# A graph layer on one core: the tail's split in halves of 1024 columns, its items in fewer row tiles, and rows of x requested at other places

**Profile.** How to read it: one execution, slowest core, us unless ns; L and a number is a source line. 1 busy time by engine, 2 the same in 40 slices (tenths; PEclk the granted TensorE clock), 3 DMA queues, 4 the chain that set the end, 5 groups by cost and what they waited for, 6 DMA issues and landing times.

```text
span 3145.8 us, 27962 instructions
## 1 busy us (share of the span) xinstructions
PE 2710.7 (86%) x10280; PEld 1730.8 (55%) x10280; DVE 2190.5 (70%) x1113; ACT 1256.9 (40%) x1871; POOL 1008.9 (32%) x726
## 2 busy tenths in 40 slices
PE   0246799999999998989999999999998788887766
PEld 0123344544444444656777777777776466665554
DVE  7889988670210001999999999999999465665544
ACT  1111100000100001455667666667665365555544
POOL 0000000000000000004555555555554488887543
PEclk9667899999999999899999999999999899999988
DMA  9999999886788884002333333333333887877765
GB/s 404 422 421 422 422 418 397 325 303 238 263 292 294 294 294 149 1 4 84 109 115 107 120 113 106 116 112 114 104 111 107 309 312 293 301 292 284 272 217 188
DMA packets 154168, 727.29 MB, mean 231 GB/s; under 512 B 20624, under 2 KB 21008, under 8 KB 83376
## 3 DMA queue, kind: packets, MB, share of 16 engines
q1 hardware_dynamic: 139392, 687.93, 58.5%
q0 software_dynamic: 12944, 33.18, 3.1%
q10 hardware_dynamic: 1696, 4.39, 0.4%
HBM read 712.77 MB, written 12.58 MB: 231 GB/s over the span
## 4 chain that ended last, share of the span: by engine, by line
PE 32%; POOL 12%; issue 4%; DMA 3%; ACT 2%; DVE 2%; SPq 0%; ACTq 0%; POOLq 0%; DVEq 0%
POOL nbr L648 10%; PE zz L973 7%; PE zz L974 6%; PE zz L975 6%; PE ab L951 3%; PE zz L968 3%; PE ab L952 3%; PE ab L953 3%; DVE tL L828 1%; DMA nbr<-hs_dram,I 1%; ACT tH L511 1%; DMA xr<-x_in 1%; PE zz L1003 1%; POOL xr L639 1%; POOL itL L585 1%
## 5 line engine op out<-in xcount | busy, mean ns | idle before, releaser
L446 ACT ACTIVATE v<-zz 128x1024 f32<-128x1024 f32 x512 | 524.4, 1026 | 434.2 <-PE zz L975 392.9
L585 POOL TENSOR_TENSOR itL<-ringS,itH 128x512 fp32r<-128x512 f32 x384 | 494.0, 1294 | 366.6 <-ACT itH L453 364.9
L770 DVE MAX8 top<-v 128x8 f32<-128x8192 f32 x64 | 555.8, 8685 | 20.9 <-ACT v L446 20.9
L828 DVE TENSOR_TENSOR tL<-ringT,tH 128x2048 fp32r<-128x2048 f32 x150 | 352.4, 2352 | 295.0 <-ACT tH L511 295.0
L776 DVE FIND_INDEX8 idx<-top,v 128x8 uint32<-128x8192 f32 x64 | 555.9, 8685 | 0.0
L648 POOL DMA_INDIRECT nbr<-hs_dram,I x256 | 445.4, 1740 | 89.3 <-issue 78.5
L928 PE MATMUL ab<-v 128*128 128x512 f32 x1088 | 472.0, 592 | 0.0
L973 PE MATMUL zz<-zTH 128*128 128x512 f32 x1024 | 438.2, 428 | 0.0
L974 PE MATMUL zz<-zTL,zTH 128*128 128x512 f32 x1024 | 408.3, 399 | 0.0
L975 PE MATMUL zz<-zTH,zTL 128*128 128x512 f32 x1024 | 407.0, 397 | 0.0
L879 PE MATMUL ab<-ring,v 128*128 128x512 f32 x608 | 279.2, 619 | 117.8 <-DMA ring<-adj_in 60.1
(11 more groups left out here) (121 smaller groups left out, 2946.2 us busy)
## 6 DMA issues: line engine op xcount, KB each, us to landing
v<-adj_in SPq DMA_DIRECT2D x264, 1024.0 KB, 4.9
ringT<-adj_in SPq DMA_DIRECT2D x160, 1024.0 KB, 5.5
ring<-adj_in SPq DMA_DIRECT2D x128, 1024.0 KB, 13.7
ringS<-adj_in SPq DMA_DIRECT2D x384, 256.0 KB, 3.0
v<-x_in ACTq DMA_DIRECT2D x8, 512.0 KB, 8.2
h_dram<-v POOLq DMA_DIRECT2D x8, 512.0 KB, 8.2
nbr<-hs_dram,I POOLq DMA_INDIRECT x256, 5.6
xr<-x_in SPq DMA_DIRECT2D x16, 256.0 KB, 5.2
```

What stands on the lines that cost most here:

```text
L446: act.activation(v[:, (t % 2) * N + p * ZP:(t % 2) * N + (p + 1) * ZP], zz[(t * NP + p) % 3][:, :], ACT.Copy).then_inc(v_copied, 1)
L585: pool.tensor_tensor(itL[:, i % HL], ringS[:, i % RS], itH[:, i % HL].bitcast(F32), ALU.subtract).then_inc(lo_ready, 1)
L770: dve.max(top8[:, t % BLK], v[:, (t % 2) * N:(t % 2 + 1) * N]).then_inc(maxed, 1)
L828: dve.tensor_tensor(tL[:, tn % 2], ringT[:, tn % RT], tH[:, tn % 2].bitcast(F32), ALU.subtract).then_inc(tl_ready, 1)
```

**Timings so far.**

- Median of three runs: 3143.44 us
- Profiled execution: its own time, its span: 3147.75 us, 3145.8 us
- Search, 1300 to 2400 us: busy TensorE, VectorE: 1070.46 us (4862 matmuls), 1066.47 us
- Last two search results of VectorE (MAX8, FIND_INDEX8): 8.69 us each, ending at 2447.5 us
- Tail, 2600 to 2700 us: busy TensorE, VectorE, ScalarE, GpSimd: 81.41, 60.94, 60.68, 86.69 us
- The same, 3000 to 3050 of 50 us: 36.20, 24.17, 22.61, 25.64 us
- DMA share, granted clock, 2600 to 2700 us: 0.80, 0.97
- DMA share, granted clock, 3000 to 3050 us: 0.67, 0.88
- ScalarE high part of a tile (128 x 2048), mean: 1.911 us
- First gather, last gather (issued): 2469.95 us, 3096.3 us

**Task.**

```
h   = relu(layernorm(x))
z   = leaky_relu(lap_mul(adj, h) @ W1 + b1, 0.1)   # lap_mul(A, h) = d * (A @ (d * h)), d = rowsum(A) ** -0.5
d2  = sq[:, None] + sq[None, :] - 2 * (z @ z.T)    # sq = row sums of z * z
S   = exp(-sqrt(max(d2, 0) + 1e-10) / 2), only the four largest of each row kept
out = x + lap_mul(S + adj, h) @ W2 + b2
```

**Change tried.** The low and high parts of a tail tile are made and multiplied in two halves of 1024 columns, with four buffers of half the size instead of two. SKIP goes from 13 to 25: the last item lies in row tile 61, not 63. The rows of x for the first four groups are requested together after tile 8, and those of group g + 4 eleven tiles after group g has closed.

```diff
-SKIP = 13
+SKIP = 25
...
-        tH = sb("tH", [P, 2, TW], F32R, tail)
-        tL = sb("tL", [P, 2, TW], F32R, tail)
+        tH = sb("tH", [P, 4, HW], F32R, tail)      # HW = TW // 2
+        tL = sb("tL", [P, 4, HW], F32R, tail)
... SyncE, in the loop over tn
-                        sp.wait_ge(th_ready, tn - RT - NATIVE + 1)
-                        sp.wait_ge(tl_ready, tn - RT - NATIVE + 1)
+                        sp.wait_ge(th_ready, 2 * (tn - RT - NATIVE) + 2)
+                        sp.wait_ge(tl_ready, 2 * (tn - RT - NATIVE) + 2)
...
-                if tn % OWN == 8:
-                    g = tn // OWN
-                    if g == 0:
-                        sp.wait_ge(top_found, T)
-                    if g >= 4:
-                        sp.wait_ge(o_made, g - 3)
-                    sp.dma_start(xr[:, g % 4], x[:, g * JT:(g + 1) * JT]).then_inc(xr_loaded[g % 4], 16)
+                if tn == 8:
+                    sp.wait_ge(top_found, T)
+                    for g in range(4):
+                        load_x4(g)
+                for g in closed_at(tn - 11):
+                    if g + 4 < C:
+                        sp.wait_ge(o_made, g + 1)
+                        load_x4(g + 4)
... ScalarE
-            def high_tile(tn):
-                act.wait_ge(t_loaded[tn % RT], 16 * (tn // RT) + 16)
-                if tn >= NATIVE + 2:
-                    act.wait_ge(tile_done, tn - 1)
-                act.activation(tH[:, tn % 2], ringT[:, tn % RT], ACT.Copy).then_inc(th_ready, 1)
+            def high_half(tn, h):
+                hn = 2 * (tn - NATIVE) + h
+                if hn >= 4:
+                    act.wait_ge(half_done, hn - 3)
+                act.activation(tH[:, hn % 4], ringT[:, tn % RT, h * HW:(h + 1) * HW], ACT.Copy).then_inc(th_ready, 1)
... VectorE
-            def low_tile(tn):
-                dve.wait_ge(th_ready, tn - NATIVE + 1)
-                if tn >= NATIVE + 2:
-                    dve.wait_ge(tile_done, tn - 1)
-                dve.tensor_tensor(tL[:, tn % 2], ringT[:, tn % RT], tH[:, tn % 2].bitcast(F32),
-                                  ALU.subtract).then_inc(tl_ready, 1)
+            def low_half(tn, h):
+                hn = 2 * (tn - NATIVE) + h
+                dve.wait_ge(th_ready, hn + 1)
+                if hn >= 4:
+                    dve.wait_ge(half_done, hn - 3)
+                dve.tensor_tensor(tL[:, hn % 4], ringT[:, tn % RT, h * HW:(h + 1) * HW],
+                                  tH[:, hn % 4].bitcast(F32), ALU.subtract).then_inc(tl_ready, 1)
... TensorE, in tail_tile
-                    pe.matmul(dst, ownH[:, u], tH[:, tn % 2, cols], start=u == 0, stop=False)
-                    pe.matmul(dst, ownH[:, u], tL[:, tn % 2, cols], start=False, stop=False)
-                    last = pe.matmul(dst, ownL[:, u], tH[:, tn % 2, cols], start=False, stop=end)
-                last.then_inc(tile_done, 1)
+                    hn = 2 * (tn - NATIVE) + r // 2
+                    if r % 2 == 0:
+                        pe.wait_ge(tl_ready, hn + 1)
+                    cols = slice(r % 2 * W, (r % 2 + 1) * W)
+                    pe.matmul(dst, ownH[:, u], tH[:, hn % 4, cols], start=u == 0, stop=False)
+                    pe.matmul(dst, ownH[:, u], tL[:, hn % 4, cols], start=False, stop=False)
+                    last = pe.matmul(dst, ownL[:, u], tH[:, hn % 4, cols], start=False, stop=end)
+                    if r % 2:
+                        last.then_inc(half_done, 1)
```

More of the change, by code:

```diff
@@ L46, in gnn_kernel @@
     TW = JT * W
+    HW = TW // 2
     ZP = 2 * W
@@ L202, in gnn_kernel @@
         tl_ready = sem("tl_ready")
-        tile_done = sem("tile_done")
+        whole_done = sem("whole_done")
+        half_done = sem("half_done")
         w2_loaded = sem("w2_loaded")
@@ L319, in store, with load_x4 @@
                              ot[:, g % 4]).then_inc(out_stored[g % 4], 16)
+            def load_x4(g):
+                sp.dma_start(xr[:, g % 4], x[:, g * JT:(g + 1) * JT]).then_inc(xr_loaded[g % 4], 16)
             sp.wait_ge(zz_ready, T * NP)
@@ L324, in _ @@
                     if tn - RT < NATIVE:
-                        sp.wait_ge(tile_done, tn - RT + 1)
+                        sp.wait_ge(whole_done, tn - RT + 1)
                     else:
-                        sp.wait_ge(th_ready, tn - RT - NATIVE + 1)
-                        sp.wait_ge(tl_ready, tn - RT - NATIVE + 1)
+                        sp.wait_ge(th_ready, 2 * (tn - RT - NATIVE) + 2)
+                        sp.wait_ge(tl_ready, 2 * (tn - RT - NATIVE) + 2)
                 sp.dma_start(ringT[:, tn % RT], at[tn // OWN, 2 * EARLY + tn % OWN].rearrange("p r w -> p (r w)")
                              ).then_inc(t_loaded[tn % RT], 16)
-                if tn % OWN == 8:
-                    g = tn // OWN
-                    if g == 0:
-                        sp.wait_ge(top_found, T)
-                    if g >= 4:
-                        sp.wait_ge(o_made, g - 3)
-                    sp.dma_start(xr[:, g % 4], x[:, g * JT:(g + 1) * JT]).then_inc(xr_loaded[g % 4], 16)
+                if tn == 8:
[6 more added lines that the diff above has]
+                        load_x4(g + 4)
                 for g in closed_at(tn - 13):
@@ L531, in _ @@
             for tn in range(NATIVE, TAIL):
-                high_tile(tn)
+                act.wait_ge(t_loaded[tn % RT], 16 * (tn // RT) + 16)
+                high_half(tn, 0)
+                high_half(tn, 1)
                 for t in nbrs_at(tn):
@@ L822, in low_rows @@
                                   ALU.subtract).then_inc(ownl_ready, 1)
-            def low_tile(tn):
-                dve.wait_ge(th_ready, tn - NATIVE + 1)
-                if tn >= NATIVE + 2:
-                    dve.wait_ge(tile_done, tn - 1)
-                dve.tensor_tensor(tL[:, tn % 2], ringT[:, tn % RT], tH[:, tn % 2].bitcast(F32),
-                                  ALU.subtract).then_inc(tl_ready, 1)
+            def low_half(tn, h):
[5 more added lines that the diff above has]
+                                  tH[:, hn % 4].bitcast(F32), ALU.subtract).then_inc(tl_ready, 1)
             def add_tail(g):
-                dve.wait_ge(tile_done, OWN * g + OWN)
+                if g == 0:
+                    dve.wait_ge(whole_done, NATIVE)
+                else:
+                    dve.wait_ge(half_done, 2 * OWN * g)
                 dve.wait_ge(nbr_turned, JT * g + JT)
@@ L856, in _ @@
             for tn in range(NATIVE, TAIL):
-                low_tile(tn)
+                low_half(tn, 0)
+                low_half(tn, 1)
                 for g in closed_at(tn - 3):
@@ L989, in tail_tile @@
                         pe.wait_ge(raw_scaled, 1)
[L990 to L995, removed]
+                elif tn == NATIVE:
+                    pe.wait_ge(ownl_ready, 2)
+                if tn >= NATIVE and u0 == RAW - BLK:
+                    pe.wait_ge(ownl_ready, 3)
                 dst = tail_bank[g % BK]
@@ L999, in tail_tile @@
                     u = u0 + r
-                    cols = slice(r * W, (r + 1) * W)
                     end = u == RAW - 1 and not nbrs_after
                     if tn < NATIVE:
-                        last = pe.matmul(dst, raw[:, u], ringT[:, tn % RT, cols], start=u == 0, stop=end)
+                        last = pe.matmul(dst, raw[:, u], ringT[:, tn % RT, r * W:(r + 1) * W], start=u == 0, stop=end)
                         continue
-                    pe.matmul(dst, ownH[:, u], tH[:, tn % 2, cols], start=u == 0, stop=False)
-                    pe.matmul(dst, ownH[:, u], tL[:, tn % 2, cols], start=False, stop=False)
-                    last = pe.matmul(dst, ownL[:, u], tH[:, tn % 2, cols], start=False, stop=end)
-                last.then_inc(tile_done, 1)
+                    hn = 2 * (tn - NATIVE) + r // 2
[7 more added lines that the diff above has]
+                        last.then_inc(half_done, 1)
+                if tn < NATIVE:
+                    last.then_inc(whole_done, 1)
             def turn_nbr(t):
```

**Predicted.** GpSimd's gathers were taken to bound the tail, ahead of the buffer loop. From 2472 us, 138 tiles at 3.85 us (531 us) reach 3003 us; ten tiles at 3.1 us and 12 us give 3046 us; forecast 3045, range 2990 to 3098 us.

**After the run.** Run time went down by 5.2%.

The kernel after the change takes 2976.09 us (median of four runs, 2973.98 to 2980.14), the kernel before 3140.57 us beside it. The ratio is 0.948, 95% interval 0.9457 to 0.9503: 164 us less. The profiled execution took 2975.5 us, its span is 2973.7 us.

A forecast was written before the change was run, and what follows sets the result against it.

The forecast's parts named there:

- What bounds the tail before: In the tail, GpSimd's gathers at 4.1 us a tile limit first; the buffer loop, 3.5 to 3.9 us, is not first.
- the term of 138 tiles at 3.85 us: Tail from first gathered rows at 2472 us to the last at 3003 us: 531 us, at the rate without x waits.
- The late rows of x: Later in the tail, requests some ten tiles ahead remove GpSimd's 96.9 us of waits, in seven pieces, for rows of x.
- The search and the items packed into 50 row tiles: Search: packing adds about 10 us, 3 to 5 returned; TensorE gains 15 us at its first split tile, gathers about 3.
- The last ten tiles and the closing additions: End of the tail: ten tiles without gathers at 3.1 us each, then closing additions of 12 us, ending at 3046 us.
- The strongest way to the other side: Tail: every gather caught at least once, 256 taking 786 us instead of about 630, ending at 3300 us; no separate chance.

**Why the prediction was wrong.**

The main cause of the gain is the split of VectorE's subtraction together with the half buffers: two limits of the tail stood at nearly the same rate, and the change lifts both. One was GpSimd's gathers, which meet VectorE's subtractions and wait for their ends; the other was the loop of ScalarE, VectorE and TensorE over two whole-tile buffers. After the change the gathers still set the pace, at a shorter wait: GpSimd waited for TensorE for 4.3 us in all. With the rows of x requested early in all of these kernels: neither lifted, 3101.8 us; VectorE in two instructions but buffers as before, 3091.0 us; half buffers but VectorE in one instruction, 3096.9 us; both lifted, 2975.2 us. Single cures bring 11 and 5 us, both together 127 us. The 5 us are a low figure: that kernel had its items packed in 50 row tiles, the three others in 52, and its first gather came 21.9 us later; from the first gather to the last it was 26 us faster. Even 11 and 26 us are far from 127 us. The other 38 us of the 164 come from the earlier requests for rows of x, which removed GpSimd's waits for them.

- **Direction right, size not.** 3045 us was forecast in a range of 2990 to 3098 us; 2976.09 us was measured, 69 us below the forecast.
- **What bounds the tail before: right.** The prediction named the gathers (0.95 us, or 2.77 us beside a subtraction, 4.1 us of them a tile) as the limit ahead of the buffer loop at 3.5 to 3.9 us. With only the x requests moved, GpSimd waited 22.6 us for TensorE in the whole tail and 25 tiles ran in 100 us, 4.0 us a tile; the loop, once the gathers were short, came round in 3.74 us a tile.
- **The step that failed: the term of 138 tiles at 3.85 us, "slightly helped by the halves".** It was forecast at 531 us, from 2472 us to 3003 us. It took 454 us, from the first gather at 2484.3 us to the landing of the last at 2938.5 us, 3.3 us a tile. The prediction held that the halves lift the loop, which is not the first limit, and that they help the gathers only as far as a gather caught by a half waits for that half alone. It then took nothing off for that: 3.85 us a tile is the rate of the whole tiles, 26 in 100 us. The trace shows the condition met for all but eight of the 256: a gather ends 0.83 us behind the end of the one instruction in which it started. Caught gathers fell from 2.64 to about 1.56 us, all gathers from 1.74 to 1.36 us. What the 256 took beyond 0.95 us each is 103 us, 0.75 us for each of 138 tiles where the prediction had 1.82: 1.8 x 1.26 + 0.75 = 3.0 us a tile, and the bias additions add 0.2 us. The loop, which would have held the tail at 3.74 us a tile, was opened by the same change. At the new rate the DMA was 0.99 to 1.00 busy and TensorE up to 98 of 100 us, so little room is left beside the gathers.
- **The late rows of x: mechanism right.** The 96.9 us of GpSimd's waits went to none. Alone the new requests brought 38 us, beside the halves 46 us. Of the rest, 24.2 us had stood behind the last gather, and 22 us came back as longer gathers (1826 against 1740 ns).
- **The search and the items packed into 50 row tiles: a gain was forecast where there is none.** It was said that TensorE gains 15 us at its first split tile and the gathers about 3 us. The raw rows did load behind the search, and their 21.79 us left the chain. But VectorE's last result came 18.3 us later than before (4.8 us of it from an earlier stage), so the first gather came 14.4 us later, TensorE's first tail product only 2.0 us sooner and its first split tile only 4.0 us sooner (2486.93 against 2490.91 us). The packed rows cost more than the 10 us forecast: VectorE's search of row 59 began 19.5 us later than before, 14.7 us of it since the search began. With the items spread over 52 row tiles as before and all else changed the kernel took 2975.15 us, the same as with 50: its first gather came 9.0 us sooner, but GpSimd waited 14 us more for TensorE. This part of the change bought nothing that could be measured.
- **The last ten tiles and the closing additions**: 43 us forecast, 35 us measured (2938.5 to 2973.7 us). The sum of the corrected terms, 2484.3 + 454 + 35 us, is the span; against the forecast the start is 12 us more, the tiles 77 us less and the end 8 us less.
- **The strongest way to the other side**, more gathers caught at 2.77 us each, did not come. More were caught (about 170 instead of 119), but nearly each waits for one half.

Not settled: after the change five gathers took about 5.1 us, one 4.0 us and two 2.9 us. All eight start 0.29 to 0.31 us into the first subtraction of a row and end 0.82 to 0.83 us behind the fourth, the third or the second of that row (one starts at 2565.65 us, the four run from 2565.35 to 2569.96 us, and it ends at 2570.79 us). Another that starts 0.31 us in waits for one. Why the eight do not get in between two halves, as the others do, is open. Open too is how much the tail would gain if the gathers cost nothing: by the trace GpSimd sets its pace, but TensorE and the DMA are close behind, and 9 us at the start of the gathers alone gave nothing.

**What to carry to other kernels.**

When the chain of waits shows one engine all along, work out the rate of the next limit before pricing its cure: here it stood at 3.74 us a tile behind gathers at 4.0, and either cure alone brought 5 to 11 us of the 127 in the whole time. Where an engine waits for the end of an instruction of another, shorter instructions on the other side shorten the wait, even at the same total work (300 subtractions took 362.3 us, 150 took 352.4 us) and although more waits occur. And a load that others wait for belongs well ahead of its need in a queue that it shares: the rows of x were never waited for once they were requested eleven tiles after the group four earlier had closed.

**What the runs showed of the hardware.**

An indirect DMA issued by GpSimd takes 0.95 us when it starts with VectorE free, and ends 0.83 us behind the end of the VectorE `tensor_tensor` in which it starts: 2.64 us on average beside those of 2.3 us, about 1.56 us beside those of 1.2 us. Between two subtractions that follow each other without a gap it nearly always gets in; eight gathers of 256 waited for two to four of them (up to 5.1 us). A gather does not hold up a subtraction that starts during it (1.22 us), but GpSimd's own `tensor_tensor` does: where a bias addition overlapped one of 1.22 us it took up to 2.86 us, and up to 3.84 us for one of 2.29 us before the change.

The 16 DMA engines moved 386 to 402 GB/s at a share of 1.00 to 1.02 while tiles of 1 MB and gathered rows ran together. The granted clock of TensorE was 0.88 where the tail stood at late rows of x (3000 to 3050 us before; 2800 to 3000 us with the halves alone, at 50 half tiles in 100 us) and 0.93 to 1.00 in the stretches of 100 us between 2500 and 3000 us that had none of these waits. A value of 0.88 is a mean of its two levels: pieces of 10 to 14 us at 1.2 GHz between pieces of 27 to 38 us at 2.4 GHz. The stalls came with the lower clock; what that added to the price of the waiting is not shown.
